# Moved attention probabilities: low halves written in place, four places for high halves, attention two half tiles later

### What does this kernel compute?

```python
qkv = jnp.einsum('bsh,oh->bso', hidden_states, Wqkv)
...
scores = jnp.einsum('bqhd,bkhd->bhqk', xq, xk) * scale
scores = jnp.where(causal[None, None, :, :], scores, jnp.float32(-1e+30))
probs = jax.nn.softmax(scores, axis=-1)
out = jnp.einsum('bhqk,bkhd->bqhd', probs, xv).reshape(b, s, N_HEADS * HEAD_DIM)
attn_output = jnp.einsum('bsd,hd->bsh', out, Wo)
```

### What does the change do?

- The low halves of the moved probabilities are written over the probabilities themselves (`probs_low` lies at the address of `probs`), and the whole of `p_t` holds high halves: four places in place of two. A high half waits for an attention that used its place only in blocks 4 and 5, in place of blocks 2 to 5.
- SyncE sends two blocks out before it brings either back, with one semaphore for each of the four blocks in place of one for all.
- `attend` begins after half tile 4 in place of half tile 2, and the calls of ScalarE and VectorE in `body` are put in another order: rope of the key first, then the split of the moved probabilities, and the output's split later.

```diff
+ATTEND_FROM = 4
...
     "o_read":     (0, 4, 6, 2),
     "p_used":     (0, 2, 0, 0),
     "turned":     (0, 4, 0, 0),
+    "moved":      (0, 1, 0, 0),
     "low_ready":  (4, 4, 0, 0),
     "nmax_ready": (4, 4, 0, 0),
     "exp_ready":  (4, 4, 0, 0),
...
         k_t = sb("k_t", [P, 2, CHUNK], F32R)
         v_tok = sb("v_tok", [P, 2, TT, HD], F32R)
         v_raw = sb("v_raw", [P, CHUNK])
-        probs = sb("probs", [P, CS, QT, QT, HG, P])
+        probs_base = (nc.sbuf_base + 63) // 64 * 64
+        ctx.enter_context(nc.sbuf_tensor("probs_room", [P, CS * QT * QT * HG * P], F32))
+        probs = nc.alloc_sbuf_tensor_at("probs", [P, CS, QT, QT, HG, P], F32, offset=probs_base)
+        probs_low = nc.alloc_sbuf_tensor_at("probs_low", [P, CS, QT, QT, HG * P], F32R, offset=probs_base)
         turned = sb("turned", [P, 3 * CHUNK])
...
             qt = n % QT
             return turned[:, qt * CHUNK:(2 * qt + 1) * CHUNK] if qt == 0 else turned[:, CHUNK:3 * CHUNK]
+        def p_place(i):
+            return p_t[:, i % 4 // 2, i % 2, :]
         def v_by_token():
             return v_raw[:].rearrange("p (a t j) -> p t a j", a=4, t=TT)
...
                 sp.wait_ge(turned_32, sec.value("turned", ahead + n + 1))
                 cols = (n % QT + 1) * CHUNK
-                sp.dma_start(turned_rows[n][:, 0:cols], turned_at(n)).then_inc(moved_out, 16)
+                sp.dma_start(turned_rows[n][:, 0:cols], turned_at(n)).then_inc(moved_out[n], 16)
             def move_in(sec, n, ahead=0):
                 b, qt = n // QT, n % QT
-                sp.wait_ge(moved_out, sec.value("turned", ahead + n + 1) * 16)
+                sp.wait_ge(moved_out[n], sec.value("moved", ahead // 4 + 1) * 16)
                 cols = (qt + 1) * CHUNK
                 for k in range(4):
                     keys = slice(32 * k, 32 * k + 32)
                     src = turned_rows[n][:, 0:cols].rearrange("(a i) (t b x) -> b i t a x", a=4, b=4, x=P)[k]
                     dst = probs[keys, b, qt, 0:qt + 1, :, :]
-                    sp.dma_start(dst, src).then_inc(moved_in, 16)
+                    sp.dma_start(dst, src).then_inc(moved_in[n], 16)
             def move_v(sec):
...
                 move_v(pre)
                 for n in range(2):
                     move_out(pre, n)
+                for n in range(2):
                     move_in(pre, n)
                 def first_tiles(sec, n0):
                     move_out(sec, 2)
                     load_stream(c, n0, TILES["pre"] + 9)
+                    move_out(sec, 3)
                     move_in(sec, 2)
-                    move_out(sec, 3)
                     move_in(sec, 3)
                 with sp.Fori(0, BODIES - 1) as g:
...
                             move_v(sec)
                     for n in range(2):
                         move_out(sec, n, 4)
+                    for n in range(2):
                         move_in(sec, n, 4)
                     load_stream(c, g * (TILES["body"] // RING), TILES["pre"] + 18)
                 first_tiles(Section("body", c, BODIES - 1), (BODIES - 1) * (TILES["body"] // RING))
...
                                                ident)
                 last.then_inc(ptb_ready, 1)
-            def attend(sec, i, used=False):
+            def attend(sec, i, moved=False):
                 b, kt, qt = BLOCKS[i]
                 pe.wait_ge(ptb_read, sec.value("ptb_read", i + 1))
                 if kt == 0:
                     pe.wait_ge(o_read, sec.value("o_read", b * QT + qt - 1))
+                p_hi, p_lo = (p_place(i), probs_low[:, b, qt, kt, :]) if moved else (p_t[:, i % 2, 0, :], p_t[:, i % 2, 1, :])
                 last = product(ob[:, qt, :], v_tok[:, 0, b * QT + kt, :], v_tok[:, 1, b * QT + kt, :],
-                               p_t[:, i % 2, 0, :], p_t[:, i % 2, 1, :], kt == 0, kt == qt)
+                               p_hi, p_lo, kt == 0, kt == qt)
                 if kt == qt:
                     last.then_inc(o_ready, 1)
-                elif used:
+                elif moved:
                     last.then_inc(p_used, 1)
             def bank_free(sec, n):
...
                 for step in range(12):
                     qkv(sec, step // 2, step % 2, 0, 0)
-                    if 2 <= step <= 7:
-                        attend(sec, step - 2, used=True)
+                    if 0 <= step - ATTEND_FROM < len(BLOCKS):
+                        attend(sec, step - ATTEND_FROM, moved=True)
                 pe.wait_ge(o_read, sec.value("o_read", 4))
                 for i in range(tiles):
                     for half in range(2):
...
             def moved_hi(sec, i):
-                if i in (2, 4, 5):
-                    act.wait_ge(o_ready, sec.value("o_ready", i // 2 if i < 5 else 3))
-                if i == 3:
+                if i == 4:
+                    act.wait_ge(o_ready, sec.value("o_ready", 1))
+                if i == 5:
                     act.wait_ge(p_used, sec.value("p_used", 1))
                 b, kt, qt = BLOCKS[i]
-                act.wait_ge(moved_in, sec.value("turned", b * QT + qt + 1) * 64)
-                nc.scalar.copy(p_t[:, i % 2, 0, :], probs[:, b, qt, kt, :, :].rearrange("p h j -> p (h j)")
+                act.wait_ge(moved_in[b * QT + qt], sec.value("moved", 1) * 64)
+                nc.scalar.copy(p_place(i), probs[:, b, qt, kt, :, :].rearrange("p h j -> p (h j)")
                                ).then_inc(ptb_hi, 1)
             def v_hi(sec):
...
                 act.wait_ge(mm_ready, sec.value("mm_ready", 0))
                 split_hi(sec, 4)
+                rope_swap(sec, 0, 0)
                 moved_hi(sec, 0)
+                split_hi(sec, 5)
                 moved_hi(sec, 1)
-                rope_swap(sec, 0, 0)
-                split_hi(sec, 5)
-                write_o_hi(sec, 0, moved=True)
-                moved_hi(sec, 2)
                 write_rope_hi(sec, 0, 0)
                 rope_swap(sec, 1, 1)
+                moved_hi(sec, 2)
+                split_hi(sec, 6)
+                write_rope_hi(sec, 1, 1)
                 moved_hi(sec, 3)
-                split_hi(sec, 6)
-                write_o_hi(sec, 1, moved=True)
+                write_o_hi(sec, 0, moved=True)
+                rope_swap(sec, 2, 2)
                 moved_hi(sec, 4)
-                write_rope_hi(sec, 1, 1)
-                rope_swap(sec, 2, 2)
-                write_o_hi(sec, 2, moved=True)
-                moved_hi(sec, 5)
                 split_hi(sec, 7)
                 write_rope_hi(sec, 0, 2)
+                moved_hi(sec, 5)
+                write_o_hi(sec, 1, moved=True)
                 rope_swap(sec, 3, 3)
-                write_o_hi(sec, 3, moved=True)
+                write_o_hi(sec, 2, moved=True)
                 split_hi(sec, 8)
                 write_rope_hi(sec, 1, 3)
                 rope_swap(sec, 4, 4)
+                write_o_hi(sec, 3, moved=True)
                 write_rope_hi(sec, 0, 4)
                 split_hi(sec, 9)
                 act.wait_ge(mm_ready, sec.value("mm_ready", 6))
...
                 b, qt = n // QT, n % QT
                 dve.wait_ge(p_ready, sec.value("p_ready", n + 1 + (ahead - CS * QT if sec.kind == "body" else 0)))
-                dve.wait_ge(moved_out, sec.value("turned", max(ahead + n - 1, 0)) * 16)
+                dve.wait_ge(moved_out[(n + 2) % 4], sec.value("moved", ahead // 4 + n // QT) * 16)
                 dve.sem_inc(passed, 1)
                 for kt in range(qt + 1):
                     dst = turned_at(n)[:, kt * CHUNK:(kt + 1) * CHUNK].rearrange("p (b h j) -> p h b j", b=4, h=HG)
...
             def moved_lo(sec, i):
                 b, kt, qt = BLOCKS[i]
                 dve.wait_ge(ptb_hi, sec.value("ptb_hi", i + 1))
-                nc.vector.tensor_tensor(p_t[:, i % 2, 1, :], probs[:, b, qt, kt, :, :].rearrange("p h j -> p (h j)"),
-                                        f(p_t[:, i % 2, 0, :]), ALU.subtract).then_inc(ptb_read, 1)
+                nc.vector.tensor_tensor(probs_low[:, b, qt, kt, :], probs[:, b, qt, kt, :, :].rearrange("p h j -> p (h j)"),
+                                        f(p_place(i)), ALU.subtract).then_inc(ptb_read, 1)
             def probs_lo(sec, i, bank):
                 dve.wait_ge(ptb_hi, sec.value("ptb_hi", i + 1))
...
             def body(sec, tiles=KT):
                 turn_probs(sec, 2)
                 split_lo(sec, 4)
+                rope_products(sec, 0, 0)
                 turn_probs(sec, 3)
                 moved_lo(sec, 0)
+                split_lo(sec, 5)
                 moved_lo(sec, 1)
-                rope_products(sec, 0, 0)
-                split_lo(sec, 5)
-                write_o_lo(sec, 0, moved=True)
-                moved_lo(sec, 2)
                 write_rope_lo(sec, 0, 0)
                 rope_products(sec, 1, 1)
+                moved_lo(sec, 2)
+                split_lo(sec, 6)
+                write_rope_lo(sec, 1, 1)
                 moved_lo(sec, 3)
-                split_lo(sec, 6)
```

(16 more changed lines are left out.)

### What does the profiler show before the change?

How to read it: one execution, slowest core, us unless ns; L and a number is a source line. 1 busy time by engine, 2 the same in 40 slices (tenths; PEclk the granted TensorE clock), 3 DMA queues, 4 the chain that set the end, 5 groups by cost and what they waited for, 6 DMA issues and landing times.

```text
span 2719.8 us, 40528 instructions
## 1 busy us (share of the span) xinstructions
PE 2670.0 (98%) x12624; PEld 2224.7 (82%) x12624; DVE 1831.3 (67%) x3548; ACT 1228.2 (45%) x2481; POOL 525.5 (19%) x676
## 2 busy tenths in 40 slices
PE   8999999999999999999999999999999999999999
PEld 7987888888887888888888788888888878888887
DVE  4447777777645777777654777777764577777765
ACT  3335444545324554555423544445442445555542
POOL 0003222222002222222100322222200222222210
PEclk9999999999999999999999999999999999999999
DMA  8533434333442444433243344433334244444323
GB/s 282 193 133 132 147 131 139 131 131 121 137 148 99 145 143 139 147 131 133 77 146 143 127 134 143 144 132 138 117 124 158 100 135 148 143 138 146 133 79 132
DMA packets 222753, 373.78 MB, mean 137 GB/s; under 512 B 21296, under 2 KB 137392, under 8 KB 222128
## 3 DMA queue, kind: packets, MB, share of 16 engines
q1 hardware_dynamic: 210976, 343.85, 37.3%
q10 hardware_dynamic: 11664, 28.49, 3.0%
HBM read 306.12 MB, written 67.18 MB: 137 GB/s over the span
## 4 chain that ended last, share of the span: by engine, by line
PE 71%; DMA 11%; DVE 5%; SPq 5%; issue 4%; POOL 2%; ACT 2%; ACTq 0%; DVEq 0%; POOLq 0%
PE mm L670 18%; PE mm L671 18%; PE mm L672 18%; DMA turned_rows<-turned 8%; SPq L577 4%; DMA probs<-turned_rows 3%; PE ob L670 3%; PE ob L672 2%; PE ob L671 2%; POOL probs L1294 2%; PE ptb L671 2%; PE ptb L672 2%; PE ptb L670 2%; DVE p_t L1398 1%; PE sc L680 1%
## 5 line engine op out<-in xcount | busy, mean ns | idle before, releaser
L670 PE MATMUL mm<-hid,w_sb 128*128 128x512 f32 (+1 forms) x1776 | 692.6, 390 | 7.8 <-DVE hid L1342 6.9
L671 PE MATMUL mm<-hid,w_sb 128*128 128x512 f32 (+1 forms) x1776 | 691.5, 389 | 0.0
L672 PE MATMUL mm<-hid,w_sb 128*128 128x512 f32 (+1 forms) x1776 | 691.4, 389 | 0.0
L1322 DVE TENSOR_TENSOR w_sb<-w_raw_sb,w_sb 128x1024 fp32r<-128x1024 f32 x395 | 531.0, 1347 | 47.1 <-ACT w_sb L988 40.5
L988 ACT CAST w_sb<-w_raw_sb 128x1024 fp32r<-128x1024 f32 x395 | 411.9, 1050 | 325.6 <-PE mm L672 288.6
L1300 POOL TENSOR_TENSOR turn<-turn,swap 128x512 f32<-128x512 f32 x160 | 261.1, 1632 | 1389.3 <-DVE swap L1375 1389.3
L670 PE MATMUL mm<-wide,w_sb 128*128 128x512 f32 (+1 forms) x1208 | 460.9, 382 | 0.0
L671 PE MATMUL mm<-wide,w_sb 128*128 128x512 f32 (+1 forms) x1208 | 459.2, 380 | 0.0
L672 PE MATMUL mm<-wide,w_sb 128*128 128x512 f32 (+1 forms) x1208 | 456.6, 378 | 0.0
L1294 POOL TENSOR_SCALAR probs<-probs,rsum 128x128 f32<-128x128 f32 (+1 forms) x512 | 264.2, 534 | 709.8 <-DVE rsum L1470 709.6
L670 PEld LDWEIGHTS mm<-hid,w_sb 128*128 128x128 f32 x1776 | 335.2, 189 | 77.3 <-DVE w_sb L1815 6.9
(11 more groups left out here) (294 smaller groups left out, 3475.5 us busy)
## 6 DMA issues: line engine op xcount, KB each, us to landing
w_raw_sb<-stream SPq DMA_DIRECT2D x369, 512.0 KB, 3.6
turned_rows<-turned SPq DMA_DIRECT2D x56, 512.0 KB, 2.7
probs<-turned_rows SPq DMA_DIRECT2D x224, 128.0 KB, 2.9
w_raw_sb<-formed SPq DMA_DIRECT2D x36, 512.0 KB, 4.6
turned_rows<-turned SPq DMA_DIRECT2D x56, 256.0 KB, 2.2
probs<-turned_rows SPq DMA_DIRECT2D x224, 64.0 KB, 2.0
acc<-x ACTq DMA_DIRECT2D x4, 2048.0 KB, 8.2
v_rows<-v_raw SPq DMA_DIRECT2D x32, 256.0 KB, 2.0
```

The lines of the kernel that those rows point to most:

```text
L670: nc.tensor.matmul(bank, w_hi_ap, x_hi_ap, start=start, stop=False, skip_group_check=True)
L671: nc.tensor.matmul(bank, w_hi_ap, x_lo_ap, start=False, stop=False, skip_group_check=True)
L672: return nc.tensor.matmul(bank, w_lo_ap, x_hi_ap, start=False, stop=stop, skip_group_check=True)
L1322: nc.vector.tensor_tensor(lo, w_raw_sb[:, s, :], f(hi), ALU.subtract).then_inc(w_lo[s], 1)
```

### What were the times without the change?

| | before |
|---|---|
| time, median of 3 runs | 2726.38 us (2724.7 to 2729.96) |
| the profiled execution | 2721.72 us, span 2719.8 us |
| TensorE matmul (PE) | 2670.0 us busy, 98% of the span, 12624 instructions |
| VectorE (DVE) | 1831.3 us busy, 67% |
| ScalarE (ACT) | 1228.2 us busy, 45% |
| GpSimd (POOL) | 525.5 us busy, 19% |
| granted TensorE clock, mean | 0.997 |
| DMA | 137 GB/s over the span |

### What did the forecast say?

The prediction took TensorE to bound the kernel, its matmuls at work for 2670.0 of 2719.8 us. Removing about 35 us of waits for the low half gave 2726.4 - 35 = 2691 us, range 2683 to 2707 us.

### Faster or slower?

New time over old: 0.9835, so faster.

The kernel after the change takes 2681.12 us (median of 4 runs, 2676.73 to 2682.5) against 2725.54 us (now 4 runs, 2723.8 to 2729.96). The ratio is 0.9835, 95% interval 0.9823 to 0.9847: faster by 44 us. The profiled executions differ less, 2682.5 against 2721.72 us, spans 2680.6 against 2719.8 us: 39.2 us.

A forecast was written before the change was run, and what follows sets the result against it.

The forecast's parts named there:

- TensorE bounds the kernel and only its waits can change: Whole kernel: TensorE's matmuls work 2670.0 of 2719.8 us; none is removed or added, so only waits can change.
- The low half's wait is the stake, and it is worth about 35 us: First matmul of an attention block, waiting for moved probabilities' low half: 29.8 us idle plus 5.6 us, about 35 us.
- its own rule: First attention matmuls: 35 ns longer over 192 blocks, 6.7 us, credited to the low half's wait by its idle-time share.
- If no new wait appears: Condition on the forecast sum, 2726.4 - 35 = 2691 us: the change brings no new wait.
- Two half tiles more, an estimate of 5 us, cover the DMA: Low-half chain before attention: 24 matmuls at 0.21 us give 5 us more, covering DMA delays like 5.3 and 4.1 us.
- The fourth block goes out, and the third comes back, 4 to 5 us later: Moved probabilities' DMA: with the key's rope before the last transposes, both some 4 to 5 us later, but asked for later.
- It takes away most waits for a place: Chain making the moved probabilities' low halves: the change removes most waits for a place; no separate size given.
- The strongest way to the other side is TensorE waiting for a bank that the rope still holds: 28 bodies: late DMA delays rope; TensorE waits for bank or first output split, 1.6 us each, 2736 us; slower chance 0.05.

### Why was the prediction right in its main mechanism and short in its size?

The main cause, outright: TensorE, which bounds the kernel, no longer waits for the low halves of the moved probabilities. That wait cost 45.9 us of TensorE's time before, with what follows right behind each wait; after the change about 2 us of it are left, and 8.2 us are lost in a new wait. Lost time is what the distances between the starts of matmuls have beyond the regular one, 0.227 us for 512 columns. A first body is the first of the seven bodies of a chunk; there are four chunks. With attention two half tiles later and the matching order alone the kernel took 0.9842 of the time of before, against 0.9835 for the whole change; with only two blocks sent out ahead it took 0.9887.

- "TensorE bounds the kernel and only its waits can change": right. At their regular distances the matmuls fill some 2649 us of either span, so what could change was the 70.9 us lost before, of which 32.0 are left.
- "The low half's wait is the stake, and it is worth about 35 us": this is the step that failed. It was summed from 29.8 us of recorded idle time and 5.6 us of longer first matmuls (5.7 by its own rule). The starts of the matmuls say 45.9 us, less the 2 us that stayed: 43.9 us. The idle time left out the first 0.16 us of each wait and all shorter waits, and the longer first matmul stood for only part of that. Another 3.6 us came back in the matmuls of q, k and v: 2.4 us of them in matmuls that ran at a granted clock of 0.50, starts 0.43 us apart, behind each of the four 3.6 us waits in the first bodies before and behind two of the shorter ones after; 1.1 us was a wait near the kernel's start, which differs between two traces of the same kernel too and so is no part of what was foreseen.
- "If no new wait appears": one did. In the first body of each chunk the attention of the second sample now waits for the low half of an earlier output, 8.2 us in all. That low half stands in VectorE's order behind the split of the last moved block, and that split still comes late because of the DMA. In three of the four first bodies the trace has ScalarE's cast of the fifth block standing 1.7 to 2.6 us for the DMA. Below is one of the three, in the kernel after: ScalarE's cast, VectorE's low halves of the last block and of the output, and TensorE's attention.

```profile
885.83 0.62 ACT L1067 CAST p_t<-probs 128x512 fp32r<-128x512 f32 x1 [2.61 <-DMA probs<-turned_rows]
...
889.18 0.69 DVE L1413 TENSOR_TENSOR probs_low<-probs,p_t 128x512 fp32r<-128x512 f32 x1
889.78 0.68 DVE L1442 TENSOR_TENSOR wide<-ob,wide 128x512 fp32r<-128x512 f32 x1
...
890.52 0.50 PE L684 MATMUL ob<-p_t,v_tok 128*128 128x512 f32 x1 [2.08 <-DVE wide L1442]
```

So the traces' difference is 43.9 + 3.6 - 8.2 = 39.3 us against 39.2 us of span; the wait ahead of the first matmul, 1.3 us longer after the change, is not in that sum.
- The measured 44.4 us are 9.4 us more than the 35 us forecast, and 5.2 us more than the traces' difference, so over half of the miss is not in the traces: the traced execution of before took 2721.72 us, 3.8 us under the median of its timed runs, and that of after 1.4 us over its own. The kernel before spread over 2721.4 to 2740.6 us in three sets of runs, the kernel after over 2676.7 to 2685.7 us in two. Whether the waits for the DMA vary that much from run to run is not shown, as no slower execution of before was traced: this part stays open.
- "Two half tiles more, an estimate of 5 us, cover the DMA": right. A half tile is 12 matmuls of 0.227 us, 2.7 us, so two are 5.4 us. In the median body of before the low half of the fifth block was ready 22.0 us in, where TensorE, unhindered, asks 21.8 us in; the sixth at 26.3 us against 25.2 us. After, they are ready at 20.3 and 23.8 us and asked for at 27.2 and 30.6 us. With the later attention and its order alone they are ready at 23.5 and 26.0 us and asked for at the same times. That is why TensorE is not held up there any more.
- "The fourth block goes out, and the third comes back, 4 to 5 us later": wrong. The DMA moves the probabilities in four blocks, and the attention takes the third as its fourth block and the fourth as its fifth and sixth. In the median body the fourth block's transposes did begin 3.2 us later (8.2 us in against 5.0), but it went out 3.4 us sooner (9.5 us in against 12.9), and the third's way back was issued at the same time (10.9 against 11.0). What was missed is what sending two blocks ahead gives back. With that alone the kernel took 0.9887 of the time of before: in one body the fourth block went out 0.9 us behind the third in place of 7.2 us, and in the median body the fifth and sixth low halves came about 1 us earlier, at 21.0 and 25.2 us. As the waits outside the first bodies were 1.4 us at most, this was enough for nearly all of them. It did nothing for the four long waits in the first bodies. The later attention with its order removes the same small waits, so the two gains overlap and do not add. Alone it also leaves the long ones, as waits for the output's split of about the same cost (13.7 us lost against 14.5 us before); with both they shrink to 8.2 us.
- "It takes away most waits for a place": there were none to take. ScalarE's cast was listed as waiting for the DMA alone, 248.5 us. With the two blocks ahead, the ratio was 0.9883 with four places and 0.9887 with two. With the later attention and two places, ScalarE did wait 115.6 us for places, but TensorE did not wait for what stood behind them; the long waits in the first bodies had the DMA ahead of them, 2.6 to 3.6 us of ScalarE's idle time in each. What the places are worth there is not settled: 0.9842 without places and early sending against 0.9835 and 0.9832 with both, intervals that overlap.
- "The strongest way to the other side is TensorE waiting for a bank that the rope still holds": this is what the later attention does in the old order. It took 1.0062 of the time of before, with 44.2 us of idle time for the rope's read in 67 waits. The new order avoids it: the swap comes ahead of the outputs' splits. And the new order with attention at its old place took 1.066, as the output's splits then come too late.

### What carries over to other kernels?

When the bounding engine waits a little in every round, take the lost time from the starts of its instructions and not from the idle column: here 30 us of idle time were 46 us lost. To ask later for a late operand and to fetch it earlier cure the same wait, so here the whole brought about the larger gain and not the sum; each also has to fit the order of the engines between, or the wait moves to the next buffer. Look apart at the first round of each loop: its wait of 3.6 us was more than twice the longest of the others (1.4 us), and fetching earlier, enough for nearly all the others, left it as long.

### What did the runs show of the hardware?

TensorE's clock can fall after a wait of a few microseconds, and need not. After each of the four 3.6 us waits of before, starts of 512-column matmuls were 0.43 us apart for some 3 us, at a granted clock of 0.50, then 0.227 us at 1.00. In the kernel after, the first bodies' waits were shorter. Behind one of 2.23 us (time lost by the starts) the records show:

```profile
891.60:894.60 3.00, 3.00 (x8) 2.32 (x8) 3.00 (x4) 0.69 (x2) 1.28 (x1) 0.50 0.00 0
```

and behind one of 2.20 us, in another chunk, the clock stayed:

```profile
2166.50:2170.00 3.50, 3.50 (x17) 2.83 (x17) 3.46 (x4) 1.52 (x3) 1.30 (x1) 1.00 0.02 7
```

So 8 matmuls in 3 us against 17 in 3.5 us, after waits of nearly the same length. It is the same with longer waits: in the kernel with the four places and two blocks ahead, but attention in its old place and order, the first bodies waited 3.56 to 3.59 us, and behind one of the four the granted clock was 0.50 (8 matmuls in 3.2 us), behind the other three 1.00 (14 or 15 in 3.0 us). The Trainium skill, "TensorE: Matmul & The Clock Gate", section "What's actually happening", names two clock states, 1.2 and 2.4 GHz; the granted clocks 0.50 and 1.00 here agree. Its section "Wait — 56ns, not 53.3ns?" gives 426.7 and 215.7 ns between starts of 512 columns; the traces here agree at the lower clock (0.43 us) and show 0.227 us at the higher, each matmul with a weight load of its own; there the measured distance decides.
